# Seeding the score banks with the bias from ScalarE, instead of with identity matmuls

### Which function is being tuned?

```python
def _L0_xattn_ref(x, encoder_output, Wq, bq, Wkv, bkv, Wo, bo):     # 16 heads of 16, context of 77 rows
    q = jnp.einsum('btc,oc->bto', x, Wq) + bq
    kv = jnp.einsum('bic,oc->bio', encoder_output, Wkv) + bkv
    ...
    att = jnp.einsum('bhtd,bhid->bhti', q, k) * (1.0 / np.sqrt(D))
    att = jax.nn.softmax(att, axis=-1)
    y = jnp.einsum('bhti,bhid->bhtd', att, v)
    ...
    return jnp.einsum('btc,oc->bto', y, Wo) + bo

def _L0_ffn_ref(x, w_freq_real, w_freq_imag, bias):                 # one 256x256 matrix, folded beforehand
    x_freq = jnp.fft.fft(x, axis=-1)
    y_freq = jnp.einsum('bnd,do->bno', x_freq, w)
    return jnp.real(jnp.fft.ifft(y_freq, axis=-1)) + bias

def _L1_xattn_ref(query_states, key_value_states, wq, wk, wv, wo, rel_bias):
    ...
    bias = compute_bias(rel_bias, T, S)                             # (1, 16, 256, 77), same for every batch row
    scores = jnp.einsum('bhtd,bhsd->bhts', q, k) + bias
    weights = jax.nn.softmax(scores, axis=-1)
    attn = jnp.einsum('bhts,bhsd->bhtd', weights, v)
    ...
    return attn @ wo
...
x = x + jnp.tanh(g_xattn[0]) * _L0_xattn_ref(_layernorm(x), ctx_1024, ...)   # x (32, 256, 256), ctx (32, 77, 256)
x = x + jnp.tanh(g_ffn[0]) * _L0_ffn_ref(_layernorm(x), ...)
x = x + jnp.tanh(g_xattn[1]) * _L1_xattn_ref(_layernorm(x), ctx_1024, ...)
x = x + jnp.tanh(g_ffn[1]) * _L1_ffn_ref(_layernorm(x), ...)                 # top 2 of 8 experts
```

### What was edited?

`query_bias` and `key_bias` leave TensorE. ScalarE now copies the bias (bf16 for the scores by query, fp32 for the scores by key) straight into the four banks, and TensorE's products accumulate onto what it wrote. ScalarE must wait until the banks have been read: by the last exponential before g = 0, by VectorE's maxima before g = 1 and before `key_bias`; TensorE waits for a new semaphore `seeded`. The split of the large bias into two fp32r parts is no longer made, and the bias gets a buffer of its own instead of sharing that of the transform matrices. The bias of the remainder tile (`rest_hi`, `rest_lo` in `by_key_rest`) stays with TensorE. The lists of stages of all three phases (`first_pass`, `one_pass`, `last_pass`) are written anew; their stages are the same. GpSimd's `bias_x` has one more wait, on a semaphore of the setup, and one buffer, `above`, is allocated and not used.

```diff
@@ -161,8 +160,7 @@
 
         vb = sb1("vb", [P, 2, 2, G * VG])
         vr = sb1("vr", [REST, 2, 2, G, GV])
-        bias_hi = sb1("bias_hi", [P, NJ, G, T], F32R)
-        bias_lo = sb1("bias_lo", [P, NJ, G, T], F32R)
+        bias_f = sb1("bias_f", [P, NJ, G, T])
         rest_hi = sb1("rest_hi", [REST, G, T], F32R)
         rest_lo = sb1("rest_lo", [REST, G, T], F32R)
         bias_t = sb1("bias_t", [P, G, NC, NJ * PK], BF16)
@@ one_pass, new order, the second layer of batch row u = 0 (one list for all engines; each keeps the stages it has)
+            run("turn", t, "t2", 0)
...
+            run("queries", t, 0, 1)
+            run("query_bias", t, 0, 0)
+            run("sums", t, 1, 0, 1, 1)
+            run("queries_hi", t, 0, 1, 1)
+            run("by_query", t, 0, 1, 0)
+            run("turn", t, "a0", 1)
+            run("maxima", t, 0, 1, 0)
+            run("turned", t, "a0", 1)
+            run("queries_lo", t, 0, 1, 0)
+            run("queries_lo", t, 0, 1, 1)
+            run("query_bias", t, 0, 1)
+            run("by_query", t, 0, 1, 1)
+            run("maxima", t, 0, 1, 1)
+            run("rows_by", t, 0, 1)
+            run("turn_max", t, 0, 1)
+            run("max_turned", t, 0, 1)
+            run("add_x", t, 0, 1)
+            run("stats", t, 1, 1)
+            run("by_key_rest", t, 0, 1)
+            run("key_bias", t, 0)
+            run("norm", t, 1, 1)
+            run("by_key", t, 0, 1)
+            run("turn", t, "t1", 1)
+            run("less_max", t, 0, 1)
...
@@ and of batch row u = 1
+            run("query_bias", t, 1, 0)
+            run("norm_start", n, 0)
+            run("divide", t, 0, 1, 1)
+            run("queries", t, 1, 1)
+            run("queries_hi", t, 1, 1, 0)
+            run("turn", t, "a1", 0)
+            run("queries_hi", t, 1, 1, 1)
+            run("by_query", t, 1, 1, 0)
+            run("turned", t, "a1", 0)
+            run("queries_lo", t, 1, 1, 0)
+            run("queries_lo", t, 1, 1, 1)
+            run("maxima", t, 1, 1, 0)
+            run("rows_by", t, 2, 0)
+            run("query_bias", t, 1, 1)
+            run("turn_start", n, 0)
+            run("add_x", t, 2, 0)
+            run("by_query", t, 1, 1, 1)
+            run("turned_start", n, 0)
+            run("maxima", t, 1, 1, 1)
+            run("values", n, 0)
+            run("turn_max", t, 1, 1)
...
+            run("key_bias", t, 1)
+            run("queries", n, 0, 0)
...
+            run("max_turned", t, 1, 1)
...
+            run("by_key", t, 1, 1)
...
@@ -1164,8 +1173,7 @@
             def bias(first):
 
                 act.wait_ge(sem("tab_in"), TABLES)
-                act.activation(bias_hi[:], bias_f, ACT.Copy).then_inc(sem("bias_hi_ready"), 1)
-                act.activation(rest_hi[:], rest_f[:], ACT.Copy).then_inc(sem("bias_hi_ready"), 1)
+                act.activation(rest_hi[:], rest_f[:], ACT.Copy).then_inc(sem("rest_hi_ready"), 1)
                 act.activation(bias_t[:], bias_t_f[:], ACT.Copy).then_inc(sem("bias_t_ready"), 1)
 
             def keys_hi(t, l):
@@ -1202,6 +1210,8 @@
                 wait(act, f"pv_done{u}", num(t, 2 * NC, l * NC))
                 act.activation(pr[u][:, 2 * n:2 * n + 2].rearrange("p j g t -> p (j g t)"),
                                sc[:, 2 * n:2 * n + 2, :].rearrange("p b n -> p (b n)"), ACT.Exp, scale=scale).then_inc(sem(f"pr_ready{u}"), 1)
+                if n == 1:
+                    hold(act, "read", f"pr_ready{u}", t, 4, 2 * l + 2)
 
             def exp_rest(t, u, l):
                 scale = DH ** -0.5 if l == 0 else 1.0
@@ -1210,6 +1220,21 @@
                 act.activation(pr_rest[u][:].rearrange("p g t -> p (g t)"), sc[0:REST, 4, :], ACT.Exp, scale=scale)\
                     .then_inc(sem(f"pr_rest_ready{u}"), 1)
 
+            def query_bias(t, u, g):
+
+                if g > 0:
+                    act.wait_ge(sem(f"mx_ready{u}"), num(t, 2 * G, G + g))
+                else:
+                    clear(act, "read")
+                act.activation(sc[:, 0:NJ, 0:NC * PK].rearrange("p j (c s) -> p j c s", c=NC),
+                               bias_t[:, g].rearrange("p c (j s) -> p j c s", j=NJ), ACT.Copy).then_inc(sem(f"seeded{u}"), 1)
+
+            def key_bias(t, u):
+
+                act.wait_ge(sem(f"mx_ready{u}"), num(t, 2 * G, 2 * G))
+                act.activation(sc[:, 0:NJ].rearrange("p j n -> p (j n)"), bias_f[:].rearrange("p j g t -> p (j g t)"), ACT.Copy)\
+                    .then_inc(sem(f"seeded{u}"), 1)
+
             def gate_exp(t, u):
 
                 act.wait_ge(sem(f"z_done{u}"), num(t, 1, 1))
@@ -1312,9 +1337,8 @@
 
             def bias(first):
 
-                dve.wait_ge(sem("bias_hi_ready"), 2)
-                dve.tensor_tensor(bias_lo[:], bias_f, bias_hi[:], ALU.subtract).then_inc(sem("bias_lo_ready"), 1)
-                dve.tensor_tensor(rest_lo[:], rest_f[:], rest_hi[:], ALU.subtract).then_inc(sem("bias_lo_ready"), 1)
+                dve.wait_ge(sem("rest_hi_ready"), 1)
+                dve.tensor_tensor(rest_lo[:], rest_f[:], rest_hi[:], ALU.subtract).then_inc(sem("rest_lo_ready"), 1)
 
             def keys_lo(t, l):
                 dve.wait_ge(sem(f"k_hi_ready{l}"), num(t, 1, 1))
...
-            def query_bias(t, u, g):
-
-                pe.wait_ge(sem("bias_t_ready"), 1)
-                clear("scores")
-                for j in range(NJ):
-                    pe.matmul(sc[:, j, 0:NC * PK], ident_b[:], bias_t[:, g, :, j * PK:(j + 1) * PK], start=True, stop=False)
-                hold("scores", f"mx_ready{u}", t, 2 * G, G + g + 1)
...
@@ -1684,44 +1690,40 @@
                     pe.wait_ge(sem(f"kb_ready{l}"), num(t, 4, 4))
                 pe.wait_ge(sem(f"q_hi_ready{u}"), num(t, 2 * G, l * G + g + 1))
                 if l == 0:
-                    clear("scores")
+                    clear(pe, "scores")
+                else:
+                    pe.wait_ge(sem(f"seeded{u}"), num(t, G + 1, g + 1))
                 for c in range(NC):
                     for j in range(NJ):
                         rows = slice(2 * DH * j, 2 * DH * (j + 1))
                         last = pe.matmul(sc[:, j, c * PK:(c + 1) * PK], q_hi[u][rows, g, c * P:(c + 1) * P], kb_hi[rows, l, g, u],
-                                         start=l == 0 and c == 0, stop=c == NC - 1)
+                                         start=l == 0 and c == 0, stop=c == NC - 1, skip_group_check=l == 1)
                 last.then_inc(sem(f"m_done{u}"), 1)
-                hold("scores", f"mx_ready{u}", t, 2 * G, l * G + g + 1)
+                hold(pe, "scores", f"mx_ready{u}", t, 2 * G, l * G + g + 1)
 
             def turn_max(t, u, l):
                 pe.wait_ge(sem(f"mx_ready{u}"), num(t, 2 * G, l * G + G))
-                clear("rest")
+                clear(pe, "rest")
                 for g in range(G):
                     last = pe.transpose(sc[:, 4, g * P:(g + 1) * P], mx[u][:, g].rearrange("p j r -> p (j r)"), ident[:])
                 last.then_inc(sem(f"max_turned{u}"), 1)
-                hold("rest", f"neg_mx_ready{u}", t, 2, l + 1)
-
-            def key_bias(t, u):
-
-                pe.wait_ge(sem("bias_lo_ready"), 2)
-                clear("scores")
-                for j in range(NJ):
-                    for b_ in (bias_hi, bias_lo):
-                        pe.matmul(sc[:, j], ident_r[:], b_[:, j].rearrange("p g t -> p (g t)"), start=b_ is bias_hi, stop=False)
-                hold("scores", f"pr_ready{u}", t, 4, 4)
+                hold(pe, "rest", f"neg_mx_ready{u}", t, 2, l + 1)
 
             def by_key(t, u, l):
 
                 pe.wait_ge(sem(f"q_lo_ready{u}"), num(t, 2 * G, l * G + G))
                 if l == 0:
-                    clear("scores")
+                    clear(pe, "scores")
+                else:
+                    pe.wait_ge(sem(f"seeded{u}"), num(t, G + 1, G + 1))
                 for g in range(G):
                     for n in range(3):
                         for j in range(NJ):
                             rows = slice(2 * DH * j, 2 * DH * (j + 1))
                             k_, q_ = passes(kb_hi[rows, l, g, u, 0:P], kb_lo[rows, l, g, u, 0:P], q_hi[u][rows, g], q_lo[u][rows, g])[n]
-                            pe.matmul(sc[:, j, g * T:(g + 1) * T], k_, q_, start=l == 0 and g == 0 and n == 0, stop=False)
-                hold("scores", f"pr_ready{u}", t, 4, 2 * l + 2)
+                            pe.matmul(sc[:, j, g * T:(g + 1) * T], k_, q_, start=l == 0 and g == 0 and n == 0, stop=False,
+                                      skip_group_check=l == 1)
+                hold(pe, "scores", f"pr_ready{u}", t, 4, 2 * l + 2)
 
             def less_max(t, u, l):
 
```

More of the change, by code:

```diff
@@ L296, in rebased, with hold, clear @@
                 held[name] = signal, (start, t[1]), per, more
+        def hold(engine, name, signal, t, per, more):
+            held[name] = signal, t, per, more
+        def clear(engine, name):
+            if name in held:
```

(292 more changed lines are left out.)

466 lines of the change are left out of this document (100 added, 366 removed).

### What did one profiled run look like?

One profiled execution on the slowest core, in us unless ns is written; L12 is line 12 of the kernel. 1 busy time (PEld: TensorE's weight loads), 2 busy tenths in 40 slices (PEclk: granted clock), 3 DMA queues, 4 the chain that ended last, 5 costly groups with the idle time before them and its releaser, 6 DMA issues.

```text
span 1812.8 us, 42025 instructions
## 1 busy us (share of the span) xinstructions
PE 1651.2 (91%) x13982; PEld 1461.1 (81%) x13983; DVE 1089.7 (60%) x2839; ACT 755.8 (42%) x1323; POOL 733.4 (40%) x1001
## 2 busy tenths in 40 slices
PE   5798999989899998989999898998839999999996
PEld 3687878778787877878787787877729999999996
DVE  2455666565666656566665656665586666666663
ACT  1332333333333333333333333333256777777674
POOL 3134333342433334243333424333244555455454
PEclk9999999989999998999999899999969999999999
DMA  3311101110110111011011101104064555555553
GB/s 118 76 29 30 39 18 39 27 45 18 42 39 17 39 27 45 17 43 39 17 39 27 45 15 44 39 17 128 18 184 74 87 87 84 84 87 84 84 87 47
DMA packets 173692, 96.45 MB, mean 53 GB/s; under 512 B 103008, under 2 KB 167392, under 8 KB 173664
## 3 DMA queue, kind: packets, MB, share of 16 engines
q1 hardware_dynamic: 147072, 60.62, 13.7%
q0 software_dynamic: 26592, 35.47, 11.8%
HBM read 44.51 MB, written 46.50 MB: 50 GB/s over the span
## 4 chain that ended last, share of the span: by engine, by line
PE 58%; issue 18%; POOL 13%; DVE 5%; ACT 3%; DMA 1%; SPq 0%; POOLq 0%; DVEq 0%; ACTq 0%
PE bank L1576 24%; PE scores L1576 11%; POOL sorted_rows L1109 4%; PE bank L1766 4%; PE scores L1766 3%; PE bank L1632 3%; PE scores L1723 3%; POOL rstd L1048 2%; POOL x L1057 2%; PE scores L1710 2%; PE bank L1816 2%; ACT routed L1224 1%; PE scores L1748 1%; DVE xn L1359 1%; PE scores L1691 1%
## 5 line engine op out<-in xcount | busy, mean ns | idle before, releaser
L1128 POOL DMA_INDIRECT out<-y,ids x142 | 222.9, 1569 | 235.3 <-ACT y L1260 155.3
L1186 ACT ACTIVATE turned_x<-bank 128x512 f32<-128x512 f32 x160 | 95.6, 597 | 371.3 <-PE bank L1632 371.3
L1387 DVE TENSOR_REDUCE mx<-scores 128x16 f32<-128x1232 f32 x128 | 183.6, 1434 | 74.5 <-PE scores L1691 66.5
L1576 PE MATMUL bank<-w,turned_x 128*128 128x256 f32 x768 | 201.4, 408 | 11.2 <-ACT turned_x L1186 10.4
L1547 DVE SCALAR_TENSOR_TENSOR h<-scores,relu 128x512 f32<-128x512 f32 x142 | 98.1, 691 | 163.2 <-ACT relu L1253 160.2
L1048 POOL TENSOR_TENSOR rstd<-var,half_power 128x2 f32<-128x2 f32 x96 | 67.8, 706 | 314.5 <-DVE var L1343 314.2
L1109 POOL DMA_INDIRECT sorted_rows<-routed,place x128 | 132.5, 1035 | 109.8 <-ACT routed L1224 43.7
L1576 PEld LDWEIGHTS bank<-w,turned_x 128*128 128x128 f32 x768 | 146.2, 200 | 35.1 <-ACT turned_x L1186 12.6
L1576 PE MATMUL scores<-xt_hi,own_hi 128*128 128x256 f32 x568 | 162.3, 286 | 7.2 <-DVE xt_lo L1534 7.2
L1576 PE MATMUL bank<-down_hi,ht_hi 128*128 x568 | 166.3, 293 | 1.0 <-ACT y L1260 1.0
L1576 PE MATMUL scores<-xt_hi,own_lo 128*128 128x256 f32 x568 | 162.0, 285 | 0.0
(11 more groups left out here) (215 smaller groups left out, 4094.6 us busy)
## 6 DMA issues: line engine op xcount, KB each, us to landing
xe<-sorted_rows SPq DMA_DIRECT2D x71, 257.0 KB
x_new<-x_rows SPq DMA_DIRECT2D x32, 256.0 KB, 2.7
out<-x_end SPq DMA_DIRECT2D x32, 256.0 KB
raw<-w_up_t SPq DMA_DIRECT2D x8, 512.0 KB, 6.3
raw<-w_down_t SPq DMA_DIRECT2D x8, 512.0 KB, 5.7
ctx<-ctx_t SPq DMA_DIRECT2D x32, 77.0 KB
vb<-v_rows SPq DMA_DIRECT2D x64, 38.5 KB
sorted_rows<-zero_rows SPq DMA_DIRECT2D x9, 257.0 KB, 5.7
```

The lines of the kernel that those rows point to most:

```text
L1128: pool.indirect_dma_start(out=acc, out_offset=bass.IndirectOffsetOnAxis(ap=ids[j % RING][:, b:b + 1], axis=0), in_=y[j % RING][:, b], in_o ...
L1186: act.activation(turned_x[u][:].rearrange("p k t -> p (k t)"), bankA[:], ACT.Copy).then_inc(sem(f"t_ready{u}"), 1)
L1387: dve.tensor_reduce(mx[u][:, g, :, 0:2 * NC], sc[:, 0:NJ, 0:NC * PK].rearrange("p j (h s) -> p j h s", s=S), AX.X, ALU.max).then_inc(sem(f ...
L1576: last = pe.matmul(dst, w_, m, start=n == 0, stop=n == len(pairs) - 1)
```

### What were the times without the change?

| | |
|---|---|
| median of 3 runs | 1813.11 us |
| span of the profiled execution | 1812.8 us |
| TensorE busy | 1651.2 us, 91% |
| VectorE busy | 1089.7 us, 60% |
| ScalarE busy | 755.8 us, 42% |
| GpSimd busy | 733.4 us, 40% |

### What was predicted before the run?

The prediction took TensorE to bound the first part: 1813 - 149 (matmuls removed) + 45 (new idle time) = 1709, taken as 1705 us because the new lists may close some old idle time; 8 times in 10 between 1670 and 1745.

### Did it help?

Slower: a run takes 3.6% more time than it did.

The changed kernel takes 1879.62 us (median of four runs, 1874.14 to 1890.9) against 1813.84 us before (median of four runs): slower by 3.65%, ratio 1.0365 with a 95% interval of 1.0342 to 1.0387. The profiled execution took 1874.14 us, with a span of 1872.4 us. The prediction was 1705 us.

What follows compares the result with a forecast made beforehand.

Steps and rivals of the forecast that it cites:

- TensorE was taken to bound the pass: First part, one pass over two batch rows: 78.3 us, of which TensorE works 73.2 and idles 5.1.
- The work removed: Identity matmuls on TensorE: 6.45 us by key and 2.8 by query, 9.3 us a pass, about 149 over sixteen.
- New idle time: TensorE's gaps while banks are seeded, between products by query: 2.5 to 3 us a pass, about 45 in all.
- at most 1.23 and 2.05: ScalarE's copies of 1232 and 2048 elements: upper limits in us each, 9.0 us a pass for all six.
- the worst wait was where it was looked for: Between two products by query of one row: maxima 1.43 us, copy 1.23 us, two handovers; u = 0 has less filler.
- more waits on VectorE: Faster first part leaves VectorE 48 us of a 72 us pass, so more waits on it; no size given.
- the old 5.1 us of idle time: TensorE's idle time per pass before the change; new lists may close some, so 1705 was taken instead of 1709.
- ScalarE stayed far from its limit: With the copies ScalarE goes from 26 to 35 us of a pass and is not the limit.
- The strongest way to the other side: Six exposed seeds a pass: 17.6 us idle against 9.3 saved, about 1945 us; chance of any slower result 0.05.

### Why was the prediction wrong?

The main cause of the slowdown is TensorE's clock. The change (ScalarE copies the bias, and the lists of stages are new) opened short gaps on TensorE, 2.7 us a pass of waits for the copies and 3.0 us of waits for normalised rows. With them TensorE ran at 1.2 instead of 2.4 GHz for 11.5 us of a mean pass, against 2.7 us before. That costs 3.3 of the 3.9 us by which a pass grew (79.4 to 83.3 us). With nine useless matmuls a pass put into five of the gaps and nothing else changed, the lower clock all but vanished (0.5 us a pass), and the kernel went from 1879.6 to 1818.6 us, level with the kernel before (ratio 1.001). The prediction was 1705 us, a gain of 108 us. Four of its steps missed, and the first alone is enough to lose the whole gain.

**TensorE was taken to bound the pass because it is busy for 73 of 78 us, so that each microsecond taken off it would leave the pass.** This is the step that failed. With no engine seeding the scores by query and by key (their bias is left out) and the old lists kept, the kernel took 1814.2 us against 1816.1 us before, no difference beyond the noise. Work taken off TensorE came back as idle time, from 5.2 to 9.3 us a pass; at full clock the pass would shrink from 78.3 to 77.2 us only. TensorE goes through its list in order, and the list holds waits on VectorE, ScalarE and GpSimd for each row: maxima, norms, transposed copies, split keys. In a pass of that run TensorE waited 5.1 us for VectorE, 3.1 us for ScalarE and 0.9 us for GpSimd. Without seeding, and carried on to full clock from passes at 0.94 to 0.98, a pass takes 77.2 us with the old lists and 77.6 with the new, nearly what it took before. So with these two lists the dependences hold a pass to about 77 us, and the prediction never priced them. Which of the links bind was not isolated, and whether another list would do better was not tried. The Trainium skill (Perfetto Trace Analysis, Identifying the Most-Contended Engine) says that matmul busy time is not a good measure of how close a kernel is to roofline. It was no measure here of what relieving TensorE would give either: 93% busy, and about 1 us of 78 to be had.

**The work removed was put at 9.3 us a pass; it was about 4.5 us.** The sum added the busy time of two groups whose matmuls overlap: each group counts the overlapped time for itself. The chain of waits of the kernel before (start us, us, what) has what they took together, 1.86 us for the eight by key and 0.52 us for four by query:

```profile
663.26 0.52 PE scores L1678 x4
...
666.25 1.86 PE scores L1710 x8
```

A pass has two of the groups of eight and four of the groups of four, 5.8 us in all. TensorE's busy time at full clock fell from 73.07 to about 68.6 us (71.43 us in the pass at clock 0.96, less 6.8 us at the lower clock times 0.41). With the new lists and TensorE still seeding it is 73.69 us, so the seeding itself is 5.1 us.

**New idle time was put at 2.5 to 3 us a pass; it was 4.9 us (10.1 against 5.2 us in a mean pass).** The copies took 1.20 and 1.88 us each, at most 1.23 and 2.05 having been allowed, and the worst wait was where it was looked for, 2.18 us ahead of the second product by query of the first row (u = 0). But the waits for the copies are 2.7 us in all. Another 3.0 us are waits for normalised rows, against 0.5 us before. They are there as well with the new lists and TensorE seeding, so the new lists bring them. The prediction had named more waits on VectorE and given them no size, and it had hoped that the new lists would close some of the old 5.1 us of idle time; with TensorE seeding they left 8.3 us.

**The clock was taken as given.** It read 0.98 before, and the sum had no term for it. Each microsecond at 1.2 GHz made a pass 0.39 us longer in the changed kernel and 0.43 us in the kernel before, measured over fourteen passes of each, so 8.8 us more of it cost about 3.4 us. The Trainium skill (TensorE: Matmul & The Clock Gate, Terms) puts the penalty at the throttled time times one minus the clock ratio, which is 0.5 here; by that rule the estimate would be 4.4 us a pass, so the runs are somewhat below it. Why is not shown: idle time at the lower clock is not the whole reason, as TensorE was busy throughout the slow stretches of the kernel before (6.80 of 6.80 us from 380.7 us on, 3.40 of 3.40 us from 404.6 us on).

What held: ScalarE stayed far from its limit (34.4 of 83 us), and the new lists do suit copies: at full clock they take 78.8 us a pass against 80.4 us with copies in the old lists. With TensorE seeding the same lists are bad, 81.9 us a pass and 1892.6 us in all, and the old lists with copies took 1891.2 us. So taking back either half of the change does not mend the kernel. The strongest way to the other side that had been named, all six seeds exposed for 17.6 us of idle time and 1945 us, is not what happened either. The time ended slower with 10 us of idle time, through the clock.

### What carries over to other kernels?

An in-order engine that is 93% busy need not be the bound. Before work is moved off it, take the work out without replacement and see what the pass becomes; here that test gave nothing beyond the noise with the old lists, and a loss of 0.9% with the new, before the cost of any copy. Take removed time from the chain of waits or from start to start, not from the sum of the busy times of overlapping groups. And look at the granted clock of each pass, before and after: relieving TensorE can open gaps that cost more in clock than the work that was taken off.

### What did the runs show of the hardware?

Useless matmuls made a kernel faster. Nine of them a pass (4.1 us), each into a bank about to be overwritten, took the changed kernel from 1879.6 to 1818.6 us, and its time at 1.2 GHz from 11.5 to 0.5 us a pass. No single gap of TensorE in the changed kernel was longer than 2.2 us in the pass looked at, and the clock fell all the same.

An fp32 matmul with a moving operand of 128x256 shows as two instructions and took 0.46 us in all at full clock (seven in a row took 3.19 us); 23 of them a pass instead of 9 took the kernel to 1913.8 us.

ScalarE can write a PSUM bank and TensorE accumulate onto it in the same pass, as the changed kernel does with the bias: a copy of 1232 elements into the banks took 1.20 us and one of 2048 elements 1.88 us, no dearer per element than reading them (1024 elements in 1.03 us).
